# The copy of k's transposed rows one masked q earlier, and batch 5's sum three tile steps later, in an attention and expert layer

## The chip, the cores and the metric

The kernel runs on one core of a Trainium2 chip. The metric is the device time of one execution in microseconds (us), the median of three runs. The profile shows one further execution, with its own time.

## The reference

Eight batches x of 512 tokens by 128 features go through one layer, in float32. A modulation vector for each batch gives shifts, scales and gates. In short:

```python
h = _layernorm(x) * (1 + ca) + sa
x = x + ga * retention(h)      # 16 heads: q and k rotated, (q k^T * decay mask) v, norm per head, silu(g) *, o_w
h = _layernorm(x) * (1 + cb) + sb
x = x + gb * experts(h)        # 8 experts, two for each token: w2 @ (silu(w1 h) * (w3 h)), weighted and summed
```

The rows of q and k are 8 wide per head, those of v 16 wide. The router picks two experts for each token; an expert is a pair of 128 to 256 products, a gated product, and one of 256 to 128.

## The kernel before

**Batches and passes.** There are eight passes, 0 to 7, one for each batch's attention. Pass i also finishes batch i-1: its second layer norm, its router and its rows for the experts. All five engines run the same order, written out by hand in a function of the same name on each (`attention_and_tiles`). ScalarE's is at L1003, TensorE's at L738.

**Groups and tiles.** Batches are grouped as (0), (1, 2), (3, 4), (5, 6), (7) for the experts. For a group, GpSimd scatters the rows of the tokens (two per token) into an HBM buffer that is sorted by expert (L1594), SyncE loads them back in chunks of up to five tiles of 128 rows (L346), and 99 tiles in all go through the experts. Tile steps (`tile_step`) are spread over 18 places of each pass; the last 48 steps stand behind the last pass, in `last_tail`. In one step TensorE transposes a tile, makes the first products of the tile before it (L688) and the second products of the tile three steps back (L700). ScalarE copies the transposed tile (L982), takes the silu (L988) and weighs the result rows (L996). VectorE multiplies silu and gate into `act_sb` (L1353). The last group's 15 tiles are 84 to 98. For them VectorE also makes a table of which token each row belongs to (L1365), from which TensorE sums the rows itself at the end (L712, L720).

**Back to the tokens.** Result rows are stored to HBM in chunks (L356). For each batch GpSimd gathers eight sets of 128 rows (L1615 and L1623), two for each of four token blocks, and `combine(g)` on VectorE sums the two, multiplies by the gate and adds to x1 (L1489, L1491, L1494). It then raises `out_ready`. That releases SyncE's store of that batch (L379), and the gather of two batches later (L1630). In the last tail VectorE runs `combine(2)` to `combine(5)` behind tile steps that the table `COMBINED_AT` names, counted from the start of the tail, and `combine(6)` behind all steps. Of the last batch only two token blocks are gathered (four fetches, L1681), since TensorE sums the other two blocks, and all four of tiles 97 and 98; `gather_ready(7)` waits for `combine(5)` and for the store of the last chunk. `last_combine` (L1521) adds the TensorE sums and these fetches.

**SyncE's order at the end** (L478 to L491): store of batch 4, weights, results of chunks 18 and 19, store of batch 5, results of chunk 20, store of batch 6, the last batch in three parts. It is one queue; a wait holds all that is behind it.

**Around the copy of k.** TensorE's short-lived results go through three PSUM banks in turn, in the order of the table `PASS`; a product waits until the bank's use three places back has been read. In passes 1 to 7 the order is kT, mod, vg0, vg1, vg2, vg3, score00: k's transposes (L551), the gates' product (L527), four products for v and g (L544 with its bias row L545), and the scores. So vg1 takes the bank of kT, and waits until ScalarE's `copy_k` (L910) has read it. Between vg2 and vg3 TensorE transposes the rows of the second norm of the batch before (`tail_transposes`, L629), which wait for ScalarE's `norm2_apply` (L928, L919), and vg3 waits until ScalarE has read vg0 (`take_values`, L905 to L908). Behind vg3 come the router's logits (L637), which wait for `tail_norm_T` (L957), and the scores (L561), which wait for all four masked q.

ScalarE's order there is `part_heads`, `copy_k`, `norm2_apply`, `take_values(0)`, the tile steps of place 6, `tail_norm_T`, `take_values(1)` to `take_values(3)`. `part_heads` (L890) writes four copies of q, each with a fourth of the heads left and the others at zero, and releases the scores behind the fourth.

Of the kernel before, what the change touches and what calls it, by code (L numbers as in the profile page):

```python
# [127 lines left out]
STEPS = ENTRY[-1] + 4  # L128
OWN = FIRST_TILE[-1]
STORED = NT - 2  # L130
COMBINED_AT = {2: 14, 3: 20, 4: 32, 5: 41}
TILE_OF = {entry: k for k, entry in enumerate(ENTRY)}
TAIL_STEP = sum(sum(row) for row in STEPS_IN)

# [1 line left out]
def program(nc, x, tables, small, vgb, ob, w13, w2, rows, results, out):  # L136
    with ExitStack() as ctx:
# [9 lines left out]
        def table(name):  # L147
            a, w = TABLES[name]
            return tab[:, a:a + w]
# [118 lines left out]
        def filled_at(i, name):  # L268

            return FILL[i, name] + 1  # L270

        def bank(i, name):
            return turn[FILL[i, name] % TURNS]
# [604 lines left out]
        def _(act):  # L878
            read = read_by["act"]

            def norm_T(i, name, dst, shift, scale):

                if i == 0:
                    act.wait_ge(modT_step, 2)
                act.wait_ge(turn_full, filled_at(i, name))
                act.activation(dst[:], bank(i, name)[:], ACT.Identity, bias=modT[:, shift, i:i + 1],
                               scale=modT[:, scale, i:i + 1])\
                   .then_inc(read, 1)

            def part_heads(i):  # L890

                if i > 0:
                    act.wait_ge(turn_full, filled_at(i - 1, f"score{T - 1}{NG - 1}"))
                else:
                    act.wait_ge(rotary_loaded[1], 16)
                act.wait_ge(qk_ready, i * 2 + 1)
                for h in range(HG):
                    last = act.activation(q_heads[:, h, :], qT[:], ACT.Copy, scale=table("own")[:, h:h + 1])  # L898
                last.then_inc(heads_ready, 1)

            def take_values(i, t):

                if t == 0 and i > 0:
                    act.wait_ge(products_ready, i * T)
                act.wait_ge(turn_full, filled_at(i, f"vg{t}"))  # L905
                ps = bank(i, f"vg{t}")
                act.copy(v_sb[:, t, :, 0:HD], ps[:, 0:VD].rearrange("p (h e) -> p h e", h=NH))
                act.activation(silu_g[:, t, :], ps[:, VD:2 * VD], ACT.Silu).then_inc(read, 1)  # L908

            def copy_k(i):  # L910
                act.wait_ge(turn_full, filled_at(i, "kT"))
                act.copy(k_rows[:], bank(i, "kT")[:].rearrange("p (t m) -> p t m", t=T))\  # L912
                   .then_inc(read, 1)
# [9 lines left out]
            def norm1_apply(i):  # L923
                if i > 0:
                    act.wait_ge(turn_full, filled_at(i - 1, "hT"))
                norm_apply(i, x_sb, norm[0], n_sb, rstd1_ready, n_ready)

            def norm2_apply(b):  # L928
                if b > 0:
                    act.wait_ge(h2T_full, b)  # L930
                norm_apply(b, x1[:, b], norm[1], n2_sb, rstd2_ready, n2_ready)

            def copy_raw(i, t):
                act.wait_ge(turn_full, filled_at(i, f"raw{t}"))

                if t >= 2 or i > 0:
                    act.wait_ge(products_ready, i * T + t - 1)
                ps = bank(i, f"raw{t}")[:].rearrange("p (h c) -> p h c", h=NH)[:, :, 0:VC]
                if i * T + t:
                    act.wait_ge(head_var_ready, i * T + t)  # L940
                act.activation(raw_sq[:], ps, ACT.Square).then_inc(squares_ready, 1)
                act.copy(raw[:, t % 2], ps).then_inc(read, 1)

            def copy_out(i, t):
                act.wait_ge(out_full, i * T + t + 1)
                act.copy(outT[:], out_bank[:].rearrange("p (g m) -> p g m", g=NG)).then_inc(outT_ready, 1)  # L946

            def copy_gated(i, t):
                act.wait_ge(turn_full, filled_at(i, f"gatedT{t}"))
                act.copy(gatedT[:], bank(i, f"gatedT{t}")[:, 0:VD].rearrange("p (n m) -> p n m", n=VH))\  # L950
                   .then_inc(read, 1)

            def tail_norm_T(b):
                act.wait_ge(h2T_full, b + 1)
                if b == 0:
                    act.wait_ge(modT_step, 4)
                act.activation(h2T[:], out_bank[:], ACT.Identity, bias=modT[:, 3, b:b + 1],  # L957
                               scale=modT[:, 4, b:b + 1]).then_inc(h2T_ready, 1)

            def copy_rows(b):  # L960

                if b >= ROWS_RING:
                    act.wait_ge(*sent(GROUP_OF[b - ROWS_RING]))
                act.wait_ge(turn_full, filled_at(b, "rows2"))
                ps = bank(b, "rows2")[:].rearrange("p (t d) -> p t d", t=T)
                act.copy(h2_rows[:, b % ROWS_RING, 0, :, 0:D], ps).then_inc(h2_copied, 1)
                act.copy(h2_rows[:, b % ROWS_RING, 1, :, 0:D], ps).then_inc(read, 1)

            def exps(n):

                m = len(GROUPS[n]) * T
                act.wait_ge(gaps_ready, 2 * (GROUPS[n][-1] + 1))
                act.activation(exp12[:, :, 0:m, :], gap12[:, :, 0:m, :], ACT.Tanh, scale=0.5).then_inc(exps_ready, 1)
# [25 lines left out]
            def tile_steps(i, place):  # L999
                for step in steps_at(i, place):  # L1000
                    tile_step(step)

            def attention_and_tiles(i, b):  # L1003
                tile_steps(i, 0)
                if b is not None:
                    copy_raw(b, T - 1)
                norm_T(i, "hT", hT, 0, 1)
                tile_steps(i, 1)
                if b is not None:
                    copy_gated(b, T - 2)  # L1010
                tile_steps(i, 2)
                tile_steps(i, 3)
                if b is not None:
                    copy_gated(b, T - 1)
                tile_steps(i, 4)
                tile_steps(i, 5)
                if b is None:
                    take_values(i, 0)
                    take_values(i, 1)
                part_heads(i)  # L1020
                copy_k(i)
                if b is not None:
                    norm2_apply(b)
                    take_values(i, 0)
                tile_steps(i, 6)
                if b is not None:
                    tail_norm_T(b)
                    take_values(i, 1)
                take_values(i, 2)
                take_values(i, 3)  # L1030
                tile_steps(i, 7)
                tile_steps(i, 8)
                copy_out(i, 0)
                tile_steps(i, 9)
                if b is not None and GROUPS[GROUP_OF[b]][-1] == b:
                    exps(GROUP_OF[b])
                copy_raw(i, 0)
                if b is not None:
                    copy_rows(b)
                tile_steps(i, 10)  # L1040
                tile_steps(i, 11)
                copy_out(i, 1)
                tile_steps(i, 12)
                tile_steps(i, 13)
                copy_raw(i, 1)
                tile_steps(i, 14)
                copy_gated(i, 0)
                copy_out(i, 2)
                tile_steps(i, 15)
                copy_raw(i, 2)  # L1050
                copy_gated(i, 1)
                tile_steps(i, 16)
                if i < B - 1:
                    norm1_apply(i + 1)
                copy_out(i, 3)
                tile_steps(i, 17)
# [32 lines left out]
        def _(dve):  # L1089
# [395 lines left out]
            def combine(g):  # L1485

                dve.wait_ge(*back(g))
                dve.wait_ge(out_ready, g)
                dve.tensor_tensor(y_sum[:], y_back[:, g % 2, 0], y_back[:, g % 2, 1], ALU.add).then_inc(sum_step, 1)  # L1489
                dve.wait_ge(sum_step, g * 2 + 1)  # L1490
                dve.tensor_tensor(y_sum[:], y_sum[:], gate_ffn[:, g].unsqueeze(1).to_broadcast([P, T, D]), ALU.mult)\  # L1491
                   .then_inc(sum_step, 1)
                dve.wait_ge(sum_step, (g + 1) * 2)
                dve.tensor_tensor(x1[:, g], y_sum[:], x1[:, g], ALU.add).then_inc(out_ready, 1)  # L1494

            def last_tail(b):
# [17 lines left out]
                for step in range(TAIL_STEP + RANK_AT, STEPS):  # L1514
                    tile_step(step)
                    for g in COMBINED_AT:
                        if COMBINED_AT[g] == step - TAIL_STEP:
                            combine(g)
# [252 lines left out]
```

## Time and profile before

| | us |
| --- | --- |
| median of the three runs | 542.61 (541.17 to 544.5) |
| the profiled execution | 542.25 |
| its span, from the first to the last instruction | 540.5 |
| TensorE busy in the span | 486.7 (90%) |
| VectorE, ScalarE, GpSimd busy | 326.6, 232.1, 279.0 |

In the rows PE is TensorE's matmul, PEld its weight load, DVE VectorE, ACT ScalarE, POOL GpSimd, SPq the queue of SyncE. L544 is line 544 of the kernel. A row of a timeline has the start in us from the span's beginning, the length in us, engine, line, operation, what is written and read, the number of merged instructions, and in brackets the idle time ahead with what ended it. A row of the chain of waits has start, length and the piece of work by which the end of the span was reached.

### The profile page before, as it was taken

To read this page: it belongs to the slowest core of one execution; us is meant where nothing else is said; L and a number is where in the kernel's file an instruction comes from. 1 tells how busy PE (TensorE), PEld (TensorE's weight loads), DVE (VectorE), ACT (ScalarE), POOL (GpSimd) and SP (SyncE) were. 2 spreads that over 40 slices of the span, in tenths; PEclk is the share of its full clock that TensorE was granted. 3 is DMA by queue.
4 is the path that set the end of the run, shared out by engine and by line. 5 is a ranking of instruction groups with operands and counts; after the bars stand their busy time and mean duration, and the time that the engine had idled before them with its cause. 6 is when DMAs were issued, how large, how long until landed. Compare 5 with 4: busy or idle time off the path is not lost.

```text
span 540.5 us, 12173 instructions
## 1 busy us (share of the span) xinstructions
PE 486.7 (90%) x3859; PEld 360.9 (67%) x3859; DVE 326.6 (60%) x1077; ACT 232.1 (43%) x632; POOL 279.0 (52%) x252
## 2 busy tenths in 40 slices
PE   4999899889998999899989998999899976998973
PEld 2467565655785677566856786678567776898973
DVE  4655777457745875657658845755677631743543
ACT  2313521462356324522573367437543453555530
POOL 2126416832352266588522854725456885574562
PEclk9999999999999999999999999999999997999988
DMA  6260034313122141132331432533324175799942
GB/s 211 90 226 1 2 144 147 85 55 139 40 84 80 59 129 44 36 83 76 99 103 59 141 98 67 148 112 102 96 66 120 51 225 145 231 318 289 281 111 58
DMA packets 55788, 62.83 MB, mean 116 GB/s; under 512 B 4976, under 2 KB 38896, under 8 KB 55600
## 3 DMA queue, kind: packets, MB, share of 16 engines
q1 hardware_dynamic: 51760, 53.86, 32.4%
q0 software_dynamic: 3968, 8.20, 5.1%
q8 instruction: 34, 0.56, 0.4%
q14 instruction: 26, 0.21, 0.1%
HBM read 42.61 MB, written 19.43 MB: 115 GB/s over the span
## 4 chain that ended last, share of the span: by engine, by line
PE 64%; POOL 11%; issue 7%; DVE 6%; DMA 6%; ACT 5%; SPq 0%; POOLq 0%; DVEq 0%; ACTq 0%
PE bank L561 12%; PE bank L688 10%; PE bank L520 6%; PE bank L591 5%; PE bank L700 5%; POOL rows L1601 5%; PE bank L736 4%; PE bank L585 4%; PE bank L544 3%; POOL y_back L1623 3%; PE bank L606 3%; PE bank L622 2%; ACT q_heads L898 2%; POOL head_rstd L1585 2%; PE bank L599 2%
## 5 line engine op out<-in xcount | busy, mean ns | idle before, releaser
L1585 POOL TENSOR_TENSOR head_rstd<-head_var,minus_half 128x16 f32<-128x16 f32 x32 | 96.4, 3011 | 116.4 <-DVE head_var L1184 116.0
L688 PE MATMUL bank<-xT,w_sb 128*128 128x128 f32 x792 | 107.3, 279 | 4.3 <-DVE act_sb L1353 3.2
L1173 DVE TENSOR_TENSOR probs<-bank,tab 128x512 f32<-128x512 f32 x128 | 82.4, 685 | 39.4 <-PE bank L591 21.1
L688 PEld LDWEIGHTS bank<-xT,w_sb 128*128 128x128 f32 x792 | 99.7, 197 | 7.6 <-issue 5.5
L1353 DVE TENSOR_TENSOR act_sb<-silu_h,bank 128x256 f32<-128x256 f32 x99 | 41.2, 417 | 72.8 <-PE bank L700 42.4
L561 PE MATMUL bank<-q_heads,kT 32*128 32x512 f32 x256 | 83.8, 638 | 0.8 <-ACT k_rows L912 0.3
L1623 POOL DMA_INDIRECT y_back<-results,dest x60 | 57.7, 962 | 39.3 <-DMA results<-y_rows 21.7
L1601 POOL DMA_INDIRECT rows<-h_rows,dest x64 | 63.4, 990 | 27.2 <-issue 19.6
L988 ACT ACTIVATE silu_h<-bank 128x256 f32<-128x256 f32 x99 | 38.1, 385 | 59.3 <-PE bank L688 59.3
L700 PE MATMUL bank<-w_sb,act_sb 128*128 x396 | 62.0, 280 | 0.8 <-issue 0.8
L736 PEld LDWEIGHTS bank<-tab 128*128 128x128 f32 x268 | 35.8, 192 | 28.9 <-issue 21.7
L700 PEld LDWEIGHTS bank<-w_sb,act_sb 128*128 128x128 f32 x396 | 53.0, 195 | 1.6 <-issue 1.6
L982 ACT COPY xT<-bank 128x128 f32<-128x128 f32 x99 | 26.3, 266 | 61.7 <-PE bank L677 61.7
L736 PE MATMUL bank<-tab 128*128 128x128 f32 x268 | 45.4, 293 | 0.0
L996 ACT ACTIVATE y_rows<-bank,tile_rows 128x128 f32<-128x128 f32 x99 | 36.4, 368 | 10.6 <-PE bank L700 4.9
L544 PE MATMUL bank<-sml,hT 128*128 128x512 f32 x64 | 33.4, 603 | 7.6 <-ACT k_rows L912 7.6
L1576 POOL TENSOR_TENSOR norm_rstd<-norm_rstd,minus_half 128x4 f32<-128x4 f32 x16 | 16.5, 1029 | 45.7 <-DVE norm_rstd L1109 45.7
L946 ACT COPY outT<-bank 128x512 f32<-128x512 f32 x32 | 18.8, 586 | 47.3 <-PE bank L591 47.3
L561 PEld LDWEIGHTS bank<-q_heads,kT 32*128 32x128 f32 x256 | 24.9, 183 | 17.8 <-issue 9.7
L677 PE MATMUL bank<-tab,tile_rows 128*128 128x128 f32 x99 | 28.7, 289 | 8.5 <-DMA tile_rows<-rows 8.5
L591 PE MATMUL bank<-probs,v_sb 128*32 128x128 f32 x1024 | 34.6, 276 | 1.1 <-DVE probs L1173 1.1
L950 ACT COPY gatedT<-bank 128x256 f32<-128x256 f32 x32 | 11.9, 372 | 51.3 <-PE bank L614 51.3
(163 smaller groups left out, 772.9 us busy)
## 6 DMA issues: line engine op xcount, KB each, us to landing
w_sb<-in_w SPq DMA_DIRECT2D x99, 256.0 KB, 3.1
tile_rows<-rows SPq DMA_DIRECT2D x15, 325.0 KB, 4.5
rows<-y_back SPq DMA_DIRECT2D x3, 1495.0 KB, 6.4
results<-y_rows SPq DMA_DIRECT2D x14, 320.0 KB, 3.7
x_sb<-in_x SPq DMA_DIRECT2D x8, 256.0 KB
rows<-y_back SPq DMA_DIRECT2D x2, 975.0 KB, 6.0
out<-x SPq DMA_DIRECT2D x7, 256.0 KB
tile_rows<-rows SPq DMA_DIRECT2D x6, 260.0 KB, 3.7
```

The costliest lines, as they stand in the source:

```text
L544: pe.matmul(ps[:], hT[:, t * P:(t + 1) * P], weight("vgw"), start=True, stop=False)
L561: filled(pe.matmul(ps[:].rearrange("p (h m) -> p h m", h=HG), kT[rows, t * P:(t + 1) * P], q_heads[rows, :, t * P:(t + 1) * P], start=True ...
L591: last = pe.matmul(ps[j * HP:(j + 1) * HP, :], v_sb[:, t, h, :], probs[:, h, :], start=(t == 0), stop=True, skip_group_check=True)
L688: last = pe.matmul(h_bank[k % 2][:, n * P:(n + 1) * P], w13_sb[:, k % WEIGHTS, n * P:(n + 1) * P], xT[:, k % 2, :], start=True, stop=True)
L700: last = pe.matmul(y_bank[:, 0:D], act_sb[:, k % ACTS, n * P:(n + 1) * P], w2_sb[:, bass.ds(tile_experts[k % 4], 1), n, :].rearrange("p o ...
L736: pe.matmul(h_bank[k % 2][:, 0:P], ident, ident, start=True, stop=True)
L988: act.activation(silu_h[:, k % 2, :], h_bank[k % 2][:, 0:I], ACT.Silu).then_inc(silu_ready, 1)
L1173: dve.tensor_tensor(probs[:, g * HG:(g + 1) * HG, :], bank(i, f"score{t}{g}")[:].rearrange("p (h m) -> p h m", h=HG), causal.unsqueeze(1). ...
L1353: dve.tensor_tensor(act_sb[:, k % ACTS, :], silu_h[:, k % 2, :], h_bank[k % 2][:, I:2 * I], ALU.mult).then_inc(act_ready, 1)
L1585: pool.tensor_tensor(head_rstd[:], head_var[:, t % 2], minus_half[:], ALU.pow).then_inc(pool_norm_step, 1)
L1601: pool.indirect_dma_start(out=rows[n], out_offset=bass.IndirectOffsetOnAxis(ap=dest[:, way, b * T + t:b * T + t + 1], axis=0), in_=h2_rows ...
L1623: pool.indirect_dma_start(out=y_back[:, g % 2, way, t, :], out_offset=None, in_=results[GROUP_OF[g]], in_offset=bass.IndirectOffsetOnAxis( ...
```

## The change

In `part_heads`, ScalarE calls `copy_k` ahead of the fourth masked q, where it came behind all four. `combine(5)` follows tile step 44 of the tail, where it followed step 41: behind VectorE's work on tile 97, the last but one, where it stood behind that on tile 94.

```diff
-COMBINED_AT = {2: 14, 3: 20, 4: 32, 5: 41}
+COMBINED_AT = {2: 14, 3: 20, 4: 32, 5: 44}
...
                 for h in range(HG):
+                    if h == 3:
+                        copy_k(i)
                     last = act.activation(q_heads[:, h, :], qT[:], ACT.Copy, scale=table("own")[:, h:h + 1])
                 last.then_inc(heads_ready, 1)
...
                 part_heads(i)
-                copy_k(i)
                 if b is not None:
                     norm2_apply(b)
```

## Rows read from the trace of the kernel before

**Rows 1.** The page: the chain that ended last, by engine.

```profile
PE 64%; POOL 11%; issue 7%; DVE 6%; DMA 6%; ACT 5%; SPq 0%; POOLq 0%; DVEq 0%; ACTq 0%
```

**Rows 2.** Who waited for line L912, the copy of k: us in total, times.

```profile
  PE bank L544: 7.6, 5
```

**Rows 3.** Timeline of ScalarE, pass 1 (first row) and pass 3.

```profile
65.33 1.65 ACT L919 ACTIVATE n_sb<-x,norm_shift,norm_rstd 128x128 f32<-128x128 f32 x4 [1.53 <-POOL norm_shift L1578]
...
166.84 2.55 ACT L898 ACTIVATE q_heads<-qT,tab 128x512 f32<-128x512 f32 x4
169.29 0.57 ACT L912 COPY k_rows<-bank 128x512 f32<-128x512 f32 x1
169.76 1.65 ACT L919 ACTIVATE n_sb<-x,norm_shift,norm_rstd 128x128 f32<-128x128 f32 x4
```

**Rows 4.** Timeline of TensorE's matmuls, pass 1 (first row) and pass 3.

```profile
67.03 0.66 PE L629 MATMUL bank<-tab,n_sb 128*128 128x128 f32 x4 [0.69 <-ACT n_sb L919]
...
166.38 0.60 PE L551 MATMUL bank<-tab,kT 128*128 128x128 f32 x4
...
170.00 1.10 PE L544 MATMUL bank<-sml,hT 128*128 128x512 f32 x2 [1.52 <-ACT k_rows L912]
...
172.24 0.60 PE L629 MATMUL bank<-tab,n_sb 128*128 128x128 f32 x4
```

**Rows 5.** Timeline of TensorE's weight loads in pass 3.

```profile
172.02 0.58 PEld L629 LDWEIGHTS bank<-tab,n_sb 128*128 128x128 f32 x4 [0.33 <-issue]
```

**Rows 6.** Timeline of VectorE in pass 7: the last step of the routing.

```profile
410.67 0.11 DVE L1345 CAST dest<-dest_f 128x16 uint32<-128x16 f32 x1
```

**Rows 7.** Timeline of GpSimd in pass 7: the first scatter.

```profile
411.73 1.07 POOL L1601 DMA_INDIRECT rows<-h_rows,dest  x1 [2.82 <-DVE dest L1345]
```

**Rows 8.** The chain of waits at the end: the last fetch for batch 5.

```profile
513.23 3.06 DMA y_back<-results,dest
```

**Rows 9.** Timeline of VectorE from the sum of batch 5 on.

```profile
516.31 0.69 DVE L1489 TENSOR_TENSOR y_sum<-y_back 128x512 f32<-128x512 f32 x1 [2.69 <-DMA y_back<-results,dest]
...
518.37 0.41 DVE L1353 TENSOR_TENSOR act_sb<-silu_h,bank 128x256 f32<-128x256 f32 x1
...
521.38 0.64 DVE L1365 TENSOR_SCALAR outT<-tab,tile_rows 128x512 f32<-128x512 f32 x1
...
525.91 0.69 DVE L1489 TENSOR_TENSOR y_sum<-y_back 128x512 f32<-128x512 f32 x1 [1.40 <-DMA y_back<-results,dest]
...
534.08 0.28 DVE L1533 TENSOR_TENSOR y_sum<-y_back 128x128 f32<-128x128 f32 x1
```

**Rows 10.** Timeline of TensorE's matmuls at the end.

```profile
518.93 1.66 PE L688 MATMUL bank<-xT,w_sb 128*128 128x128 f32 x8 [3.00 <-DVE act_sb L1353]
...
530.94 1.06 PE L720 MATMUL bank<-y_rows,k_rows 128*128 128x128 f32 x8
```

**Rows 11.** Timeline of ScalarE at the end: silu of tiles 95 and 96.

```profile
513.96 0.38 ACT L988 ACTIVATE silu_h<-bank 128x256 f32<-128x256 f32 x1 [0.48 <-PE bank L688]
...
515.41 0.39 ACT L988 ACTIVATE silu_h<-bank 128x256 f32<-128x256 f32 x1 [0.48 <-PE bank L688]
```

**Rows 12.** Timeline of GpSimd: first fetch of batch 5, last of 6, first and last of 7.

```profile
504.41 0.95 POOL L1623 DMA_INDIRECT y_back<-results,dest  x1 [9.66 <-DMA results<-y_rows]
...
523.32 0.94 POOL L1623 DMA_INDIRECT y_back<-results,dest  x1 [0.30 <-issue]
527.29 0.95 POOL L1623 DMA_INDIRECT y_back<-results,dest  x1 [3.04 <-DMA results<-y_rows]
...
531.05 0.94 POOL L1623 DMA_INDIRECT y_back<-results,dest  x1 [0.30 <-issue]
```

**Rows 13.** Timeline of SyncE's queue: stores of chunk 18, batch 5, chunk 20.

```profile
499.48 0.43 SPq L363 DMA_DIRECT2D results<-y_rows  x1
...
518.48 0.40 SPq L381 DMA_DIRECT2D out<-x  x1
...
523.90 0.36 SPq L363 DMA_DIRECT2D results<-y_rows  x1
```

## The prediction

> **What bounds the kernel now.** I read the page first, then the chain of waits, then the timelines of ScalarE, TensorE, VectorE, GpSimd and SyncE's queue around the two places that the change touches. The chain that ended last runs through TensorE for 64% of the span, through GpSimd for 11%, VectorE and DMA 6% each and ScalarE 5% [rows 1]. So TensorE sets the pace nearly everywhere, and a wait of TensorE is worth what it lasts, if the work behind it moves up too.
>
> The copy of k is such a wait: vg1 waited for it 7.6 us in 5 passes, 2, 3, 5, 6 and 7, and in each of them by nearly the same 1.5 us [rows 2]; pass 3 stands for all, with 1.52 us [rows 4]. In passes 1 and 4 there is next to no such wait. There TensorE waits a little later for the rows of the second norm, and ScalarE itself has stood idle 1.53 us for GpSimd ahead of them [rows 3, 4].
>
> The end is another matter. VectorE stands in `combine(5)` until the last fetch for batch 5 has landed, at 516.31, after 2.69 us of idling [rows 8, 9], and TensorE with it: its first products of tile 97 start at 518.93, after 3.00 us [rows 10]. The results of chunk 20 are late in turn, and GpSimd waits 3.04 us for their store before it fetches for batch 7 [rows 12]. That last wait is what the tail is worth, for behind it nothing is free until the end.
>
> **Part 1: the copy of k one q earlier.** ScalarE's four masked q start at 166.84 and the copy at 169.29, so one q takes (169.29 - 166.84) / 4 = 0.61 us of the queue [rows 3]. The copy then starts at 168.68 and not at 169.29. Its operand is there: the transposes of k end at 166.98, 1.70 us before [rows 4]. Today vg1 follows the copy's end (169.86) by 0.14 us; it would start at 169.39, 0.61 us earlier.
>
> What is late next are the rows of the second norm. ScalarE's five operations take the same time in either order, so the norm still starts at 169.76 and ends at 171.41 [rows 3]. TensorE's weight load for their transposes starts now at 172.02 [rows 5], 0.61 us earlier at 171.41: the same instant. The cover is used up exactly. In pass 1, where TensorE does wait there, the transposes start 0.05 us behind the norm's end (65.33 + 1.65 = 66.98, then 67.03) [rows 3, 4]. So I take 0.61 - 0.05 = 0.56 us a pass. Ends: 0.61 if the load is early enough anyway. If the hop is the 0.14 us of the copy, and the transposes lose the 0.06 us by which they are longer after a wait (0.66 against 0.60) [rows 4], it is 0.41 us. Below nothing only if ScalarE pays for the new order (a rival).
>
> The fourth q ends where the copy ended, some 5 us ahead of the scores that need it. In passes 1 and 4 ScalarE's idle time of 1.53 us swallows the change in both directions. In pass 0 the scores wait for the copy and for the fourth q, and the later of the two ends at the same time as before. So 5 x 0.56 = 2.8 us, with ends 5 x 0.41 = 2.05 and 5 x 0.61 = 3.05.
>
> Does it reach the end of the span? Behind vg1 the logits, the router, the routing and the scatter follow one another. In pass 7 GpSimd has been idle for 2.82 us when the routing's last step releases the first scatter [rows 6, 7], so the scatter moves up whole. Tiles, stores and gathers of the tail hang on that. I count the 2.8 us in full.
>
> **Part 2: batch 5's sum behind tile 97.** What goes is VectorE's wait ahead of the work on tile 95. TensorE then goes on at its own step, 513.96 to 515.41 = 1.45 us a tile by ScalarE's silu [rows 11]. The silu of tile 97 comes at 515.41 + 1.45 = 516.86, VectorE's product of 0.41 us at about 517.3, then the table of 0.64 us [rows 9], and `combine(5)` starts at about 518.2. The fetch has landed by then (516.31), so nothing waits. The three sums take what they take today until the next product, 518.37 - 516.31 = 2.06 us [rows 9]. Behind them queue VectorE's product and table of tile 98 (at 520.3), `combine(6)` and `last_combine`. TensorE has six half sums and two second products for that time.
>
> The three sums release two things, both later than now. SyncE's store of batch 5 starts 0.11 us behind them, now at 518.48, then at 520.4, and takes 0.40 us of the queue [rows 13]. The store of chunk 20 is behind it in the same queue: about 520.8, where it is now 523.90 [rows 13]. Its rows are ready by then: tile 96 is weighed two steps after its silu, about 519. From that store's start to the first fetch it is now 527.29 - 523.90 = 3.39 us [rows 12, 13], which gives 524.2. But GpSimd's fetches for batch 6, which don't move, end at 523.32 + 0.94, and the next can start 0.30 us later, at 524.56 [rows 12]. So GpSimd's wait of 3.04 us goes, and its own run of fetches is late next: 527.29 - 524.56 = 2.73 us are gained there.
>
> The last of the four fetches then starts at 528.32, since they take 531.05 - 527.29 = 3.76 us [rows 12]. From a last fetch to the sum that waits for it, the trace has 525.91 - 523.32 = 2.59 and 516.31 - 513.23 = 3.08 us [rows 8, 9, 12]. The last sums start at 530.91 to 531.40, now 534.08, where the fetch was not what VectorE waited for; from there to the end of the span, 6.42 us, nothing changes. That gains 3.17 to 2.68; I take the middle, 2.9 us. TensorE's sums are no bound: from tile 97's first products to their end they take 532.00 - 518.93 = 13.07 us now [rows 10], and from 515.93 on they end by 529.0 even at that length.
>
> The low end is a slow store of chunk 20. Chunk 18's store took 504.41 - 499.48 = 4.93 us to the first fetch [rows 12, 13], with weight loads in flight. With 4.93 the fetches start at 525.7 and the gain is 2.02 to 1.53 us. The row nearest by is chunk 20's own, 3.39 us, which I use, though it had 5.4 us of distance to the store of batch 5 and will have 0.4 us.
>
> The Trainium skill speaks against this step, in "DMA: Bandwidth & Descriptors", section "Queues, rings and completion order": a transfer's completion signal is written only after all earlier writes of the same DMA engine. By that rule the store of chunk 20 isn't done before that of batch 5 just ahead of it, and the first rival below is what would follow.
>
> **The sum.** 2.8 + 2.9 = 5.7 us. The profiled execution takes 542.25 us, of which 540.5 are the span and 1.75 lie around it; it would take 536.55. It is 0.36 us under the median of the runs, so on the median: 542.61 - 5.7 = 536.9 us. Ends of the sum: 2.05 + 1.53 = 3.6 and 3.05 + 3.17 = 6.2 us.
>
> **Rivals.**
> - *The store of chunk 20 lands late behind the store of batch 5.* For: 0.4 us between them, and chunk 18's 4.93 us in company. Against: both are issued when weight loads are over. The tail gives about 1.8 us, the sum 4.6: 538.0 us.
> - *ScalarE pays for the new order.* An operation is 2.55 - 3 x 0.61 = 0.72 us long and takes 0.61 us of the queue [rows 3]; if the overlap of about 0.1 us is lost on both sides of the copy, the norm is 0.2 us late, and TensorE with it, plus 0.06 us. A pass then gives 0.3 us: 1.5 + 2.9 = 4.4, so 538.2 us.
> - *The tail gives nothing.* TensorE's products after its stall took 1.66 us a tile [rows 10]; if it were to run so in the tail for another reason, its sums and not the fetches would end last. Only part 1 is left: 539.8 us. Against: without a stall there is no cause in sight.
> - *Slower: the wait in the middle of ScalarE's run costs a full release.* GpSimd took 411.73 - 410.78 = 0.95 us from a release to its start [rows 6, 7]. If ScalarE paid that ahead of the copy and again behind it, the norm would be 1.9 us late. Five passes would lose 1.9 - 0.56 = 1.34 us each, passes 1 and 4 0.37 us each beyond their idle time: 7.4 us lost against 2.9 gained, 547.1 us. It decides from about 1.1 us a pass on. Against: the same wait stands ahead of the copy today, and the copy starts on the 0.61 us grid as if there were none.
>
> **Chances.** Forecast 0.60, the late store 0.15, ScalarE's price 0.10, nothing from the tail 0.08, slower 0.03, and 0.04 for a gain over 6.2 us. The range of 535.6 to 539.8 us takes in both ends of the sum, the first three rivals, and some 0.8 us for the spread of a median, and leaves out the slower case and little else. About 1% is what a measurement of this kernel can tell from no change; that lies at 537.2 us, just above the forecast. Of the forecast's chance two thirds fall below it, 0.40, and 0.06 from the others: faster 0.46. Of the slower case I give 0.02 to prices that carry it past 548.0 us, slower by over 1%. The rest is 0.52.
>
> **What would show it.** Right: vg1's wait for the copy near 0.9 us in five passes; the second norm's transposes with no wait or one of some 0.05 us; no wait of VectorE in `combine(5)`; no 3 us gap on TensorE near the end; the fetches for batch 7 straight behind those for batch 6. Wrong: ScalarE's q and copy off the 0.61 us grid, a gap of GpSimd before those four fetches, or last sums that wait for TensorE.

## The result, and the profile after

The change makes the kernel a little faster: 540.65 us (median of 20 runs, 536.89 to 544.12) against 543.15 us before (20 runs, 539.71 to 545.38), a ratio of 0.995 with a 95% interval of 0.9929 to 0.997. That is 2.5 us where 5.7 were forecast, and 0.85 us above the upper end of the range. The profiled execution took 538.35 us, of which 536.6 are the span (before: 542.25 and 540.5). So the two traces lie 3.9 us apart, more than the medians do; both gaps have to be explained. Executions far above a kernel's fastest are left out of all comparisons here.

The chain of the changed kernel is still TensorE's, with GpSimd's share up, as in [rows 1]:

```profile
PE 62%; POOL 14%; issue 7%; DMA 6%; DVE 5%; ACT 5%; POOLq 0%; SPq 0%; DVEq 0%; ACTq 0%
```

Who waited for the copy of k, now line L914, in us and times; [rows 2] had 7.6 us:

```profile
  PE bank L544: 4.5, 5
```

ScalarE in pass 3, after; it answers to [rows 3]:

```profile
165.07 1.93 ACT L900 ACTIVATE q_heads<-qT,tab 128x512 f32<-128x512 f32 x3
166.91 0.56 ACT L914 COPY k_rows<-bank 128x512 f32<-128x512 f32 x1
167.37 0.72 ACT L900 ACTIVATE q_heads<-qT,tab 128x512 f32<-128x512 f32 x1
167.99 1.64 ACT L921 ACTIVATE n_sb<-x,norm_shift,norm_rstd 128x128 f32<-128x128 f32 x4
```

TensorE's matmuls in pass 1 (first row) and pass 3, after; they answer to [rows 4]:

```profile
66.12 0.66 PE L629 MATMUL bank<-tab,n_sb 128*128 128x128 f32 x4 [0.83 <-ACT n_sb L921]
...
167.62 1.10 PE L544 MATMUL bank<-sml,hT 128*128 128x512 f32 x2 [0.90 <-ACT k_rows L914]
...
169.85 0.60 PE L629 MATMUL bank<-tab,n_sb 128*128 128x128 f32 x4
```

Their weight load, after [rows 5]:

```profile
169.68 0.53 PEld L629 LDWEIGHTS bank<-tab,n_sb 128*128 128x128 f32 x4 [0.39 <-ACT n_sb L921]
```

The reader is to see three things. The copy stands one q earlier, (166.91 - 165.07) / 3 = 0.61 us a q, and the norm begins 167.99 - 165.07 = 2.92 us behind the first q, as in [rows 3] (169.76 - 166.84 = 2.92): ScalarE pays nothing for the order. vg1's wait fell from 1.52 to 0.90 us. And the second norm's transposes, the next in line, have no wait in pass 3: their weight load does now wait for the norm, and starts 0.05 us behind its end at 169.63, but the matmuls follow vg1's start by 2.23 us as before (2.24).

In the tail, VectorE's timeline, after (first and last of the three sums of batch 5, the table of tile 98, the last add of fetched rows); [rows 9] had a wait of 2.69 us:

```profile
514.79 0.68 DVE L1490 TENSOR_TENSOR y_sum<-y_back 128x512 f32<-128x512 f32 x1
...
516.23 0.69 DVE L1495 TENSOR_TENSOR x<-y_sum,x 128x512 f32<-128x512 f32 x1
...
517.17 0.48 DVE L1366 TENSOR_SCALAR k_rows<-tab,tile_rows 128x512 f32<-128x512 f32 x1
...
530.13 0.29 DVE L1534 TENSOR_TENSOR y_sum<-y_back 128x128 f32<-128x128 f32 x1 [1.90 <-DMA y_back<-results,dest]
```

TensorE, after, at the last tile and at the last sums; [rows 10] had 3.00 us of idling ahead of the first and sums that ended at 532.00:

```profile
513.88 1.06 PE L688 MATMUL bank<-xT,w_sb 128*128 128x128 f32 x8
...
522.91 1.06 PE L720 MATMUL bank<-y_rows,k_rows 128*128 128x128 f32 x8
```

SyncE's queue, after: store of batch 5, store of chunk 20 [rows 13].

```profile
516.95 0.40 SPq L381 DMA_DIRECT2D out<-x  x1
517.39 0.51 SPq L363 DMA_DIRECT2D results<-y_rows  x1
```

GpSimd, after: the first fetch of batch 5, the two long ones of batch 6 and its last, and the four of batch 7 [rows 12]:

```profile
501.85 0.94 POOL L1624 DMA_INDIRECT y_back<-results,dest  x1 [11.82 <-DMA results<-y_rows]
...
515.66 1.35 POOL L1624 DMA_INDIRECT y_back<-results,dest  x1 [0.30 <-issue]
517.32 1.15 POOL L1624 DMA_INDIRECT y_back<-results,dest  x1 [0.30 <-issue]
...
521.27 0.94 POOL L1624 DMA_INDIRECT y_back<-results,dest  x1 [0.30 <-issue]
522.93 0.94 POOL L1624 DMA_INDIRECT y_back<-results,dest  x1 [0.71 <-issue]
524.17 1.18 POOL L1624 DMA_INDIRECT y_back<-results,dest  x1 [0.30 <-issue]
525.65 1.15 POOL L1624 DMA_INDIRECT y_back<-results,dest  x1 [0.30 <-issue]
527.10 0.98 POOL L1624 DMA_INDIRECT y_back<-results,dest  x1 [0.30 <-issue]
```

Both waits that the sum was moved for are gone, VectorE's and TensorE's, and GpSimd's of 3.04 us is down to 0.71. But from the first fetch of batch 5 to the last add of fetched rows it is 530.13 - 501.85 = 28.28 us, where it was 534.08 - 504.41 = 29.67 and should have become 26.5 to 27.0. So this part gave 1.4 us and not 2.9. Against the middle of the forecast, 26.74 us, the missing 1.54 us are all in the last fence, within rounding. The way from the first fetch to the last of batch 6 takes 19.42 us for 18.91 (0.51). The step to the first of batch 7 takes 1.66 for 1.24 (0.42), its four fetches 4.17 for 3.76 (0.41), and the last landing 3.03 for 2.84 (0.19). The first and third of these come from single fetches of 1.15 to 1.35 us, where [rows 12] had 0.94 and 0.95. Two rows side by side tell why they may be long: the fetch at 515.66 started while VectorE's sums of batch 5 (514.79 to 516.92) were running. In all, the two traces add up to 3.1 us for the copy and 1.4 us for the tail, 4.5 us.

### The profile page after: what moved, and what is told of

The parts are those of the page before. It is cut to its first block, busy times and chain, and to the rows that moved or that the text cites. A ratio compares the mean times of both kernels' runs of the same rounds, so it can differ in the third digit from the quotient of the medians.

```text
span 536.6 us, 12173 instructions
## 1 busy us (share of the span) xinstructions
PE 484.5 (90%) x3859; PEld 359.4 (67%) x3859; DVE 326.9 (61%) x1077; ACT 231.8 (43%) x632; POOL 279.2 (52%) x252
## 4 chain that ended last, share of the span: by engine, by line
PE 62%; POOL 14%; issue 7%; DMA 6%; DVE 5%; ACT 5%; POOLq 0%; SPq 0%; DVEq 0%; ACTq 0%
PE bank L561 11%; PE bank L688 11%; POOL rows L1602 6%; PE bank L520 5%; PE bank L700 5%; PE bank L591 5%; POOL y_back L1624 4%; PE bank L585 4%; PE bank L736 4%; PE bank L544 4%; POOL head_rstd L1586 3%; PE bank L606 3%; PE bank L622 2%; DMA rows<-h_rows,dest 2%; PE bank L677 2%
## 5 line engine op out<-in xcount | busy, mean ns | idle before, releaser
L688 PE MATMUL bank<-xT,w_sb 128*128 128x128 f32 x792 | 106.0, 277 | 2.1 <-ACT xT L984 1.8
L688 PEld LDWEIGHTS bank<-xT,w_sb 128*128 128x128 f32 x792 | 98.4, 195 | 5.5 <-issue 2.8
```

The source lines that it names most:

```text
L688: last = pe.matmul(h_bank[k % 2][:, n * P:(n + 1) * P], w13_sb[:, k % WEIGHTS, n * P:(n + 1) * P], xT[:, k % 2, :], start=True, stop=True)
```

## The experiments

**Each part alone.** All four kernels of this group were timed on one chip, beside the kernel before at 543.75 us (18 runs). First the copy alone:

```diff
-COMBINED_AT = {2: 14, 3: 20, 4: 32, 5: 44}
+COMBINED_AT = {2: 14, 3: 20, 4: 32, 5: 41}
```

> The copy of k ahead of the fourth q, batch 5's sum where it was. Theory A (what the two traces show up to the last scatter: five waits shorter by 0.61 us each, all of it carried to the end): 3.0 us less than before. Theory B (the tail, where the DMA engines are full, gives part of a head start back): the last scatter is issued some 3 us earlier in the profile, and the time falls by 1 to 2 us only. Rival C (the copy does nothing for the time): within 0.5 us of before.

539.65 us (7 runs), ratio 0.9911 [0.988, 0.9943]. From the second norm of pass 1 to pass 7's first scatter its trace takes 341.32 us; the kernel before takes 344.70 and two later kernels with the old order 344.37 and 344.39. (The two other traces of the old order, with 346.21 and 346.33, have a fall of the clock in that stretch.) So the copy is worth 3.1 us up to there, five times 0.61. The median fell by 4.1 us, and the interval allows 3.1 to 6.5: theory B's 1 to 2 us lie outside it.

The sum alone, with the copy back behind the four q:

```diff
                 for h in range(HG):
-                    if h == 3:
-                        copy_k(i)
...
                 part_heads(i)
+                copy_k(i)
```

> Batch 5's sum three steps later, the copy of k where it was. Theory A (as in the changed kernel's profile: the run of 20 fetches is 1.4 us shorter and nothing else moves): 1.4 us less than before. The prediction's own term: 2.9 us less. Rival C (GpSimd's fetches end when they end, for the store of chunk 20 is late): within 0.5 us of before.

543.33 us (12 runs), ratio 0.9982 [0.9957, 1.0007]: no difference that can be measured. In its trace the tail is shorter all the same, 27.75 us from the first fetch of batch 5 to the last add, and the pieces are those of the change: GpSimd waits for the store of chunk 20, and one fetch takes 1.45 us.

```profile
528.54 0.94 POOL L1623 DMA_INDIRECT y_back<-results,dest  x1 [1.03 <-DMA results<-y_rows]
529.79 1.45 POOL L1623 DMA_INDIRECT y_back<-results,dest  x1 [0.31 <-issue]
```

The changed kernel itself, with no edit, on the same chip:

> The changed kernel once more, beside its two halves on one chip. If the halves add up, its gain is that of the first plus that of the second. Theory B (the tail gives back): the stretch from the last scatter's issue to the first fetch for batch 5, 20.7 us before and 22.8 us in the profile of the change, is over 22 us again. If that stretch was chance, it is 20 to 21.5 us here.

537.98 us (6 runs), ratio 0.9896 [0.9865, 0.9928]: this time 5.7 us, the forecast's size, with the same rows as above (waits of 0.9 us, 28.32 us of tail). So something apart from these rows moves the medians by about 3 us. The stretch from the last scatter to the first fetch of batch 5, which theory B wanted over 22 us, takes 20.35 us here.

The change with chunk 20's store ahead of batch 5's:

```diff
-            store(5)
             store_results(20)
+            store(5)
             store(6)
```

> The change, with SyncE's store of batch 5 behind the store of chunk 20 and not ahead of it. Theory: the store of chunk 20 took 4.76 us to GpSimd's release because batch 5's 256 KB lie just ahead of it; without them it takes about 3.4 us and starts earlier, the 0.71 us gap of GpSimd ahead of batch 7's fetches is gone, and the time is 0.4 to 1.5 us under the change's. Rival: the fetches for batch 6 are the bound anyway, and the time is that of the change within 0.4 us.

537.73 us (6 runs), ratio 0.9867 [0.9832, 0.9902]. GpSimd's wait is gone: the first fetch of batch 7 follows 1.25 us behind the last of batch 6 (0.30 <-issue). The tail is 27.65 us, and the long fetches are still there, so the order of the stores explains about 0.4 to 0.6 us and not the rest. The median lies only 0.25 us under that of the change in its own order, within the rival's 0.4, and the intervals overlap.

**Products to keep TensorE busy.** TensorE idles some 6 to 7 us in the tail for the rows of tile 61 (6.61 us before, 6.36 after), and its granted clock falls there. These kernels add 18 products of the identity ahead of that tile, whose results nobody reads; nothing is left out. All four share a chip and the kernel before at 543.37 us (25 runs).

```diff
                 for s in range(GATED_AT, TAIL_AT):
+                    if TILE_OF.get(TAIL_STEP + s) == FIRST_TILE[3]:
+                        pe.wait_ge(act_ready, next_h[0] - 1)
+                        for _ in range(18):
+                            pe.matmul(h_bank[next_h[0] % 2][:, 0:P], ident, ident, start=True, stop=True)
                     tile_step(TAIL_STEP + s)
```

The kernel before with them:

> The kernel before, with 18 products of the identity (about 5.2 us of TensorE) put into its 6.6 us wait for tile 61's rows, in the last tail. Theory D (that idle stretch drops the granted clock to its lower level, and how long it stays there differs from execution to execution and costs up to 3 us): the clock holds through 440 to 458 us, the time from the scatter's start in pass 7 to the last group's first scatter falls from 62.9 us to under 60, the median falls by 2 to 4 us against before, and the spread of the runs (5.8 us before) by half. Rival: the products delay the tail; the time is that of before or more, and the spread stays.

The change, the sum alone, and the change with chunk 20's store first, each with them:

> The whole change with the same 18 products. Theory D with the terms of the traces (copy 3.0 to 3.4 us, sum 1.4 us): 4.5 us less than the filled kernel before, with a narrow spread. The prediction's terms: 5.7 us less. If the first measurement's 2.5 us were the change's own size and not an accident of the clock: 2.5 us less.

> Batch 5's sum later, the copy of k where it was, with the 18 products. From the profiles: 1.3 us less than the filled kernel before (first fetch for batch 5 to the last sums 28.0 us against 29.5). The prediction's term: 2.9 us less.

> The whole change, the store of chunk 20 ahead of that of batch 5, and the 18 products. Theory (chunk 20 is slow behind batch 5): 0.6 us less than the filled change, and GpSimd's fetches for batch 7 0.30 us behind those for batch 6. Rival: no difference within 0.4 us. This would be the fastest of all.

541.08 us (13 runs, ratio 0.9943 [0.9916, 0.997]) for the kernel before; 536.88 (6 runs, 0.988 [0.9831, 0.9929]) for the change; 539.32 (12 runs, 0.993 [0.9894, 0.9965]) for the sum alone; 537.93 (8 runs, 0.9897 [0.9859, 0.9934]) for the last. The idle time fell to about 2 to 3 us, but the clock still fell in three of the four traces (0.80 from 440 to 460 us in the filled kernel before). The median of the kernel before fell by 2.3 us, within the 2 to 4 that were set down, but neither its clock nor its spread (538.31 to 546.18 us) came out as theory D had it. The clock stayed at 1.00 throughout that stretch in the sum alone:

```profile
440.00:460.00 20.00, 16.24 (x141) 1.00 0.63 190
```

There, from pass 7's first scatter to that of the last group, the trace takes 60.91 us, where it takes 62.91 in the kernel before. That is one trace; the filled change and the last kernel, at 0.91 there, take 63.27 and 62.43 us. By the medians of this group the change is worth 541.08 - 536.88 = 4.2 us and the sum 1.8, which is also what its tail lost (29.12 us in the filled kernel before, 27.32 in the filled sum). The last kernel was to be the fastest and is not: in the filled change GpSimd's fetches for batch 7 follow straight on in its own order of stores too (0.30 <-issue, tail 27.49 us), so the exchange had nothing left to win (27.68 us).

**Narrow sums.** `combine` of batches 5 and 6 works on one token block of four and leaves out the sums of the other three; each kernel has one execution. VectorE's operations are then 128 wide and take 0.29 us in place of 0.69. Once with chunk 20's store first and once in the change's own order:

```diff
+                n = 1 if g in (5, 6) else T
-                dve.tensor_tensor(y_sum[:], y_back[:, g % 2, 0], y_back[:, g % 2, 1], ALU.add).then_inc(sum_step, 1)
+                dve.tensor_tensor(y_sum[:, 0:n], y_back[:, g % 2, 0, 0:n], y_back[:, g % 2, 1, 0:n], ALU.add).then_inc(sum_step, 1)
...
-                dve.tensor_tensor(x1[:, g], y_sum[:], x1[:, g], ALU.add).then_inc(out_ready, 1)
+                dve.tensor_tensor(x1[:, g, 0:n], y_sum[:, 0:n], x1[:, g, 0:n], ALU.add).then_inc(out_ready, 1)
```

> The change with chunk 20's store ahead of batch 5's, and with combine of batches 5 and 6 on one token of four (the sums of the other three are left out), so that VectorE's three operations are 128 wide and not 512. Theory: GpSimd's four long fetches (1.15 to 1.36 us) come from VectorE's 512-wide operations of two operands that run beside them. They go: each of the 20 fetches takes at most 1.06 us, the last one starts about 23.9 us behind the first (24.47 with the full sums), and the last sums start 26.5 to 27.0 us behind it (27.65). Rival: the fetches are slowed by the stores and weight loads in flight or by GpSimd itself; then two or three still take 1.15 to 1.36 us and the last sums come 27.5 us or more behind the first fetch.

> The change in its own order of stores, with combine of batches 5 and 6 on one token of four. Theory: the long fetches go as in the run above (at most 1.06 us each). Chunk 20's store is still some 5 us late to the first fetch for batch 7 since it lies behind batch 5's, but both are issued about 1.2 us earlier, so GpSimd waits less than 0.3 us for it or not at all: last sums 26.5 to 27.3 us behind the first fetch (28.28 in the change). Rival: as above, long fetches stay, 27.5 us or more.

GpSimd in the first of the two, around the narrow sums of batch 5, and the last fetch:

```profile
515.34 0.95 POOL L1625 DMA_INDIRECT y_back<-results,dest  x1 [0.30 <-issue]
516.59 1.08 POOL L1625 DMA_INDIRECT y_back<-results,dest  x1 [0.30 <-issue]
517.98 0.94 POOL L1625 DMA_INDIRECT y_back<-results,dest  x1 [0.31 <-issue]
...
525.47 0.94 POOL L1625 DMA_INDIRECT y_back<-results,dest  x1 [0.30 <-issue]
```

VectorE in the same kernel: the table of 512 that runs beside the fetch of 1.08 us, and the last add.

```profile
516.38 0.48 DVE L1366 TENSOR_SCALAR k_rows<-tab,tile_rows 128x512 f32<-128x512 f32 x1
...
528.14 0.29 DVE L1535 TENSOR_TENSOR y_sum<-y_back 128x128 f32<-128x128 f32 x1 [1.30 <-DMA y_back<-results,dest]
```

The fetches of 1.15 us and more are gone (1.08 us is the longest, 0.02 above what was set down), and the last add comes 528.14 - 501.60 = 26.54 us behind the first fetch of batch 5. With the full sums and the same order of stores it was 27.65. Of these 1.11 us, 0.60 are in the fetches (23.87 from the first to the last, where it was 24.47) and 0.51 in the last landing (2.67 for 3.18), which varies like this between traces. In the change's own order it is 527.59 - 501.06 = 26.53 us, with no fetch over 0.97 and GpSimd straight on, though chunk 20's store came 5.71 us ahead of the fetch, issued 4.46 us before the last fetch of batch 6 began (515.36 and 519.82). Both lie at the forecast's 26.5 us, and the fetches alone take 23.87 and 23.76 us for its 18.91 + 1.24 + 3.76 = 23.91: with VectorE's wide sums out of the way its sum for the tail comes true. The stores and the fetches are the same, so the rival, that the traffic or GpSimd itself makes the fetches long, falls.

**Size and clock.** The change and the copy alone once more (a third chip, before at 542.67 us):

> The changed kernel as it is, once more. By the first measurement (0.995) the change is worth 2.5 us; by the second (0.9896) 5.7 us. Theory: the first was drawn down by executions in which TensorE's granted clock stayed low for longer near 450 us; the change itself is worth what the rows give, some 3.4 us of the copy and 1.4 us of the sum, 4.8 us, a ratio of 0.991, with 0.988 to 0.995 as the range; at like mean clocks the executions lie 4.5 to 5.2 us under those of the kernel before. Rival: the change itself makes the long low stretch more frequent. Then at least two in five of its executions lie at a mean clock of 0.979 or less, the kernel before has clearly fewer, and the ratio is about 0.995.

> The copy alone, once more, beside the whole change in the same call. Theory: about 3.4 us under the kernel before (ratio 0.994), and the whole change some 1.4 us under it; at like mean clocks 3.0 to 3.6 us under the kernel before. Rival: the sum is worth nothing or costs, then the whole change isn't under the copy alone at like clocks.

The change took 538.08 us (6 runs), ratio 0.9908 [0.9872, 0.9945], with one execution at a mean clock of 0.979; the copy alone 539.25 (12 runs), 0.9942 [0.9913, 0.997]. Both as the theory set down. Then the change and the sum alone in one more measurement (before at 543.1 us, 23 runs):

> The changed kernel once more, for the mean clock of its executions. So far 10 of its 20 executions in the first measurement lay at 0.979 or less, and 1 of 12 in two others; the kernel before had 6 of 59. Theory: the first measurement's lot was one of that measurement, not of the change. Then at most a quarter of these executions lie at 0.979 or less, and the ratio is 0.988 to 0.992 (4.8 us less is 0.991). Rival: the change itself makes the long low stretch more frequent. Then a third or more lie there, the kernel before beside it has clearly fewer, and the ratio is 0.994 to 0.997 again.

> The sum of batch 5 alone, once more: 6 of its 12 executions lay at 0.979 or less, and its ratio was 0.9982. Theory: by its rows it is worth 1.4 us, a ratio of 0.9974, with some 0.995 to 0.999 by the lot of the clock. Rival: the later sum costs clock; then half of its executions lie at 0.979 or less again and the ratio is 0.998 or more.

The change took 539.07 us (12 runs), ratio 0.9934 [0.9907, 0.9961], between the two forecasts, with 4 of 12 executions at 0.979 or less against 1 of 23 of the kernel before; that leans to the rival. The sum took 543.96 us (12 runs), ratio 1.0011 [0.9981, 1.0041], with 8 of 12: as the rival had it. GpSimd in the change's trace here shows the store's price most plainly, the first fetch of batch 7:

```profile
522.95 0.94 POOL L1624 DMA_INDIRECT y_back<-results,dest  x1 [1.31 <-DMA results<-y_rows]
```

All executions whose clock is known, by kernel (the filled ones aside): their number, and the median in us, by the mean granted clock of the execution.

```
              0.986 and up   0.983-0.985   0.980-0.982   0.979 or less   all
before        15  540.46     34  542.72    25  544.60     6  546.02      80
copy alone     8  537.67      5  539.66     2  541.38     4  541.66      19
sum alone      1  540.45      6  541.74     3  544.00    14  544.00      24
the change     6  537.52     15  538.56     8  539.05    15  541.08      44
```

A straight line through the executions of each kernel gives 543.0, 539.65, 542.0 and 538.7 us at a mean clock of 0.983. So at like clocks the copy is worth 3.3, the sum 1.0 and the change 4.3 us, near the 3.1, 1.4 and 4.5 us of the traces, and a little under the 4.5 to 5.2 us that were set down for the change. The last two may still be too large by some 0.7 us, an estimate from the traces behind 515 us. There the clock's falls take 3.7 us of full clock from the kernel before, and 4.2 to 4.9 us from the four traces of the change, all of it behind TensorE's last product, where it costs nothing. So at the same mean clock the change has had more clock where it counts, and 0.001 of mean clock goes with 0.5 to 0.6 us on these lines. Much of the difference between the measurements goes with the clock.

Where the clock falls, the windows show. The kernel before:

```profile
440.00:460.00 20.00, 12.52 (x94) 0.83 0.58 168
...
518.00:521.00 3.00, 2.07 (x11) 0.73 0.49 131
521.00:524.00 3.00, 3.00 (x22) 0.71 0.24 63
```

The changed kernel:

```profile
440.00:460.00 20.00, 13.26 (x98) 0.83 0.63 179
...
518.00:521.00 3.00, 3.00 (x29) 1.00 0.70 196
521.00:524.00 3.00, 2.96 (x27) 1.00 0.20 49
```

The copy alone:

```profile
440.00:460.00 20.00, 13.16 (x68) 0.66 0.44 127
```

Columns are the window, its length, TensorE's busy time and instructions, granted clock, DMA share and GB/s. 0.83 or 0.66 over the same 20 us, with the same code ahead of them, is a difference between executions: from pass 7's first scatter to that of the last group the four traces with 0.66 to 0.68 take 65.48 to 65.65 us, and those with 0.83 take 62.17 to 63.01. That is some 3 us for one stretch. Other traces have a shorter fall elsewhere (0.97 from 150 to 200 us in the change's repeat, 0.94 from 90 to 120 in the sum alone).

## Why the prediction missed

**Part 1, the copy: right, a little small.** Five waits fell by 0.61 us each (7.6 to 4.5 us), passes 1 and 4 gave next to nothing, and TensorE there waits a little longer for the norm (0.69 to 0.83 us), as the prediction had it. The step that was too careful is the hop of 0.05 us. It is there, but the weight load pays it and not the matmuls. That makes 3.1 us for 2.8, at the upper end of 3.05. "I count the 2.8 us in full" holds as a mean only. Past pass 7 single traces of both orders differ by up to 3 us, from the low clock near 450 us and from the last scatter to the first fetch of batch 5 (20.35 to 22.84 us in the four traces of the change).

**Part 2, the sum: the path right, the term of 2.9 us twice what came.** VectorE's wait, TensorE's gap and most of GpSimd's went. The failed step is "its own run of fetches is late next", at the durations of the trace before: it holds nearly every fetch at 0.94 us, and the tail gave 1.4 us. With the sum moved, three operations of VectorE run beside fetches on which the end now depends, and then those of batch 6 beside the fetches of batch 7; such fetches became long (how, stands in the last section). Narrow sums show it: 26.54 and 26.53 us, with 28.17 to 28.32 in the four traces of the change (and 29.12 to 30.13 in the four with the old sum). In the kernel before GpSimd had 3 us to spare, and a long fetch ahead of that wait cost nothing. But the warning stood in its trace. Beside the sum of batch 2, VectorE's first and third operation and the fetches that started during them:

```profile
468.89 0.68 DVE L1489 TENSOR_TENSOR y_sum<-y_back 128x512 f32<-128x512 f32 x1
...
470.33 0.69 DVE L1494 TENSOR_TENSOR x<-y_sum,x 128x512 f32<-128x512 f32 x1
```

```profile
469.19 1.20 POOL L1623 DMA_INDIRECT y_back<-results,dest  x1 [0.30 <-issue]
470.70 1.14 POOL L1623 DMA_INDIRECT y_back<-results,dest  x1 [0.30 <-issue]
```

**The late store, the first rival: true, and a part.** Behind batch 5's store, chunk 20's reaches the first fetch after 5.54 us (517.39 to 522.93), and 4.59, 5.26 and 6.12 us in the repeats; the kernels with the old sum have 2.95 to 3.39. The store itself lands (signals that it is done) 3.0 to 5.2 us after its start in the nine traces where it stands right behind batch 5's, and 2.1 to 2.5 us in the four with the old sum. With the two stores exchanged it is 2.5 and 2.2 us (the filled exchange and the narrow sums), with the same fetches beside it, so it is the place in the queue that makes it late. Behind batch 5's store it lands 0.7 to 3.1 us later than that one, in the six traces that show both. This agrees with the Trainium skill, "DMA: Bandwidth & Descriptors", section "Queues, rings and completion order", that a transfer's signal comes only after all earlier writes of the same DMA engine. With the stores exchanged GpSimd waits for nothing. But fetches of batch 6 cover most of it: in the four traces of the change it costs 0.15 to 1.0 us over the 1.24 us that separate two fetches. The prediction took the chunk's own 3.39 us for the nearest row and noted that it had 5.4 us of distance; chunk 18's 4.93 was nearer. The rival's time, 538.0 us, is by chance almost what the traces' 4.5 us give, 542.61 - 4.5 = 538.1.

**The other rivals.** ScalarE pays nothing, and the slower case has no trace. For "the tail gives nothing" the prediction saw no reason why TensorE ran 1.66 us for a tile's products behind its stall. The windows name it: the granted clock was 0.73 and 0.71 there, behind 3 us of idling, and is 1.00 in the change, with 1.06 us for a tile's products. TensorE's sums are no bound now.

**From one execution to a median.** The prediction laid its sum on the median by one shift of 0.36 us. The profiled execution of before ran at a mean clock of 0.987, as the best 15 of 80 did, and the changed one at 0.986, among the best 6 of 44. That the shift would be the same for both kernels is the second step that failed: the profiled executions lie 3.9 us apart, the first medians 2.5. In the first measurement 10 of the change's 20 executions lay at 0.979 or less. Their mean clock, 0.980, stands for some 1.3 us over 0.983 by the slope of the change's line, which is most of what parts 2.5 from 4.3 us; the clock of the kernel before isn't on record there. The later measurements gave 5.7, 5.0 and 3.6 us by their ratios. What stays open is why the sum alone and the change have such executions more often (14 of 24 and 15 of 44, against 6 of 80). In the profiled ones the falls that cost time lie between 60 and 500 us, ahead of the first instruction that the moved sum touches, at 515. So within an execution it can't be the sum's doing, and whether the program's layout, the chips or the measurements are behind it was not tried. Open with it is what the sum alone is worth in the median: its two plain measurements show no difference (0.9982 and 1.0011), the filled pair 1.8 us.

## What to carry to other kernels

When a wait goes and another engine's own run of work is late next, take that run's durations from a stretch in which it has the company that it will get, and look for which operations of its neighbours will slide beside it. Here that stretch was at hand, at the sum of batch 2. Where two stores go out back to back, count the second's landing from that of the first. And before a gain of under 1% is read off one trace, look at the granted clock: here it moved single executions by more than either edit.

## What the runs showed of the hardware

- A fetch of GpSimd (an indirect DMA, 0.94 us) that starts while VectorE runs a 512-wide operation on two operands in SBUF, the on-chip memory, ends about 1.5 us behind the start of that operation, nearly whatever its own start. Started 0.06 us behind, it took 1.45 us; 0.15 us, 1.35; 0.36 us, 1.15; 0.49 us, 1.02; 0.65 us, 0.95. All 64 such fetches in the sixteen traces, started 0.06 to 0.51 us behind, end 1.49 to 1.55 us behind it, 36 of them in the tail and 28 beside the sum of batch 2, and so do 21 scatters. It is as if its 0.94 us began only 0.57 us into the operation's 0.69. Started at most 0.04 us behind, a fetch takes its 0.94 us. Behind a table product of 512 (0.48 us, one wide operand) the end lies at 1.29 to 1.33 if the fetch started 0.14 to 0.38 us behind. Where one of the two operands lies in PSUM (`bank`), nothing happens: 16 fetches and 24 scatters, started 0.06 to 0.51 us behind the products of L1173, which also take 0.69 us, kept 0.94 to 0.96. Such a pair of the kernel before, VectorE and GpSimd:

```profile
245.29 0.69 DVE L1173 TENSOR_TENSOR probs<-bank,tab 128x512 f32<-128x512 f32 x1 [0.29 <-PE bank L561]
```

```profile
245.52 0.95 POOL L1623 DMA_INDIRECT y_back<-results,dest  x1 [0.30 <-issue]
```

So it is not VectorE's being busy, but where it reads. This agrees with the Trainium skill, "SBUF — State Buffer", section "SBUF: two separate sides": the two engines share a pair of ports, an operation of VectorE with two inputs in SBUF takes the pair against one of GpSimd that reads SBUF, and whoever comes second is blocked until the first is done. A fetch reads its row numbers (`dest`) from SBUF. In the other direction the traces differ from that rule, and they decide: 147 of VectorE's wide sums that began while a fetch or a scatter was running took 0.68 to 0.72 us, no longer than the others.
- TensorE's granted clock fell to its lower level (0.50, that is 1.2 of 2.4 GHz) within a gap of some 6 us in which the engine idled, and it came back late in some executions. In the copy alone the gap of 6.02 us ended at 445.97 and the level was 0.50 from 445 to 458 us; the router's eight products of the last group took 1.88 us there and 1.06 in the change. 18 products in the gap cut the idling to about 2 to 3 us and did not keep the clock up in three traces of four: it fell behind 1.94 us of idling in the filled kernel before, and held through 2.31 us in the filled sum.
